# Attention over 77 words: softmax per row with turned probabilities, in place of softmax per column

### What is the reference?

```python
def mha(xq, ctx, wq, wk, wv, wo, bo):
    b, sq, _ = xq.shape
    sk = ctx.shape[1]
    q = (xq @ wq).reshape(b, sq, H, DH).transpose(0, 2, 1, 3)
    k = (ctx @ wk).reshape(b, sk, H, DH).transpose(0, 2, 1, 3)
    v = (ctx @ wv).reshape(b, sk, H, DH).transpose(0, 2, 1, 3)
    scores = jnp.einsum('bqhd,bkhd->bhqk', q, k) / math.sqrt(DH)
    attn = jax.nn.softmax(scores, axis=-1)
    out = jnp.einsum('bhqk,bhkd->bhqd', attn, v)
    out = out.transpose(0, 2, 1, 3).reshape(b, sq, INNER)
    return out @ wo + bo
...
x = mha(h1, h1, attn1_wq, attn1_wk, attn1_wv, attn1_wo, attn1_bo) + x
...
x = mha(h2, context, attn2_wq, attn2_wk, attn2_wv, attn2_wo, attn2_bo) + x
```

### What does the change do?

The attention over the words gets a function of its own. Scores are made once, with queries in the rows and the four tiles of 128 queries side by side (616 columns for two heads). VectorE takes the maximum per row and subtracts it, ScalarE takes the exponential, VectorE sums and inverts, GpSimd multiplies; eight transposes on TensorE then put the keys in the rows, ScalarE copies that out of PSUM, and V is weighed. Four pairs are under way at a time. Each turn of TensorE has five matmuls on zeros. There are three buffers for the weights, and the weights of the output projection are loaded in the same stage.

```diff
@@ -2329,6 +2329,174 @@
         project_out(nc, k, [wos[:, c, :] for c in range(NP3)], [oT[:, c, :] for c in range(NP3)], x, bo)
 
 
+def words_attention(nc, k, srcT, keysT, keys, w_qkv, wo, bo, x):
+
+    cnt = keys[0][0][1]
+    NP3 = NH3 // 2
+    pairs = [(n, b) for n in range(NP3) for b in range(B)]
+    NG = len(pairs)
+    FILL = 5
+    with ExitStack() as ctx:
+        w = [sbuf(ctx, nc, f"w{u}", [P, 3, P]) for u in range(3)]
+        q = [sbuf(ctx, nc, f"q{u}", [P, T]) for u in range(2)]
+        kk = [sbuf(ctx, nc, f"kk{u}", [P, cnt]) for u in range(2)]
+        V = [sbuf(ctx, nc, f"V{u}", [P, P]) for u in range(4)]
+        wos = sbuf(ctx, nc, "wos", [P, NP3, D])
+        nmax = sbuf(ctx, nc, "nmax", [P, 2, 2, TPB])
+        total = sbuf(ctx, nc, "total", [P, 2, 2, TPB])
+        prob = sbuf(ctx, nc, "prob", [P, 2, 2, TPB, cnt])
+        turned = sbuf(ctx, nc, "turned", [P, 2, 2, T])
+        oT = sbuf(ctx, nc, "oT", [P, NP3, B * T])
+        zeros = sbuf(ctx, nc, "zeros", [P, T], BF16)
+        scale = 1.0 / math.sqrt(DH3)
+
+        with stage(nc, "zeroed wo_in load0 load1 load2 made kept scored topped lowered raised summed inverted divided flipped "
+                       "flat av out") as (block, s):
+            load = (s.load0, s.load1, s.load2)
+
+            @block.sync
+            def _(e):
+                for n in range(NP3):
+                    if n >= 3:
+                        e.wait_ge(s.made, B * (n - 2))
+                    e.dma_start(w[n % 3][:], w_qkv[n]).then_inc(load[n % 3], 16)
+                    if n == 2:
+                        e.dma_start(wos[:], wo.rearrange("(c p) n -> p c n", p=P)).then_inc(s.wo_in, 16)
+                e.wait_ge(s.wo_in, 16)
+
+            @block.tensor
+            def _(e):
+
+                def project(G):
+                    n, b = pairs[G]
+                    k0 = keys[b][0][0]
+                    e.wait_ge(load[n % 3], 16 * (n // 3 + 1))
+                    if G:
+                        e.wait_ge(s.kept, 3 * G)
+                    e.matmul(k.ps[:, 0, :], w[n % 3][:, 0, :], srcT[:, b * T:(b + 1) * T], start=True, stop=True)
+                    e.matmul(k.ps[:, 1, 0:cnt], w[n % 3][:, 1, :], keysT[:, k0:k0 + cnt], start=True, stop=True,
+                             skip_group_check=True)
+                    e.matmul(k.ps[0:cnt, 1, P:2 * P], keysT[:, k0:k0 + cnt], w[n % 3][:, 2, :], start=False, stop=True,
+                             skip_group_check=True).then_inc(s.made, 1)
+
+                def score(G):
+                    e.wait_ge(s.kept, 3 * G + 2)
+                    if G:
+                        e.wait_ge(s.lowered, G)
+                    for i in range(TPB):
+                        for a in range(2):
+                            head = slice(DH3 * a, DH3 * (a + 1))
+                            mm = e.matmul(k.ps[:, 2 + a, i * cnt:(i + 1) * cnt], q[G % 2][head, i * P:(i + 1) * P],
+                                          kk[G % 2][head, :], start=(i == 0), stop=True, skip_group_check=True)
+                    mm.then_inc(s.scored, 1)
+
+                def flip(G):
+                    e.wait_ge(s.divided, G + 1)
+                    if G:
+                        e.wait_ge(s.flat, G)
+                    for a in range(2):
+                        for i in range(TPB):
+                            mm = e.transpose(k.ps[0:cnt, 4 + a, i * P:(i + 1) * P], prob[:, G % 2, a, i, :], k.ident)
+                    mm.then_inc(s.flipped, 1)
+
+                def weigh(G):
+                    e.wait_ge(s.flat, G + 1)
+                    e.wait_ge(s.kept, 3 * G + 3)
+                    if G:
+                        e.wait_ge(s.out, G)
+                    for a in range(2):
+                        mm = e.matmul(k.ps[DH3 * a:DH3 * a + DH3, 6, :], V[G % 4][0:cnt, DH3 * a:DH3 * a + DH3],
+                                      turned[0:cnt, G % 2, a, :], start=True, stop=True, skip_group_check=True)
+                    mm.then_inc(s.av, 1)
+
+                e.wait_ge(s.zeroed, 1)
+                for G in range(-2, NG + 1):
+                    if G + 2 < NG:
+                        project(G + 2)
+                    if 0 <= G + 1 < NG:
+                        score(G + 1)
+                    for _ in range(FILL):
+                        e.matmul(k.ps[:, 7, :], zeros[:, 0:P], zeros[:], start=True, stop=True)
+                    if 0 <= G < NG:
+                        flip(G)
+                    if G >= 1:
+                        weigh(G - 1)
+
+            @block.scalar
+            def _(e):
+
+                def keep(G):
+                    e.wait_ge(s.made, G + 1)
+                    if G >= 2:
+                        e.wait_ge(s.scored, G - 1)
+                    e.activation(q[G % 2][:], k.ps[:, 0, :], ACT.Copy).then_inc(s.kept, 1)
+                    e.activation(kk[G % 2][:], k.ps[:, 1, 0:cnt], ACT.Copy).then_inc(s.kept, 1)
+                    if G >= 4:
+                        e.wait_ge(s.av, G - 3)
+                    e.activation(V[G % 4][0:cnt, :], k.ps[0:cnt, 1, P:2 * P], ACT.Copy).then_inc(s.kept, 1)
+
+                def raise_(G):
+                    e.wait_ge(s.lowered, G + 1)
+                    e.activation(prob[:, G % 2], prob[:, G % 2], ACT.Exp, scale=scale).then_inc(s.raised, 1)
+
+                def flatten(G):
+                    e.wait_ge(s.flipped, G + 1)
+                    if G >= 2:
+                        e.wait_ge(s.av, G - 1)
+                    e.activation(turned[0:cnt, G % 2], k.ps[0:cnt, 4:6, :], ACT.Copy).then_inc(s.flat, 1)
+
+                for G in range(-2, NG + 1):
+                    if G + 2 < NG:
+                        keep(G + 2)
+                    if 0 <= G + 1 < NG:
+                        raise_(G + 1)
+                    if 0 <= G < NG:
+                        flatten(G)
+
+            @block.vector
+            def _(e):
+
+                def lower(G):
+                    at = k.ps[:, 2:4, 0:TPB * cnt].rearrange("p a (i n) -> p a i n", n=cnt)
+                    e.wait_ge(s.scored, G + 1)
+                    e.tensor_reduce(nmax[:, G % 2], at, AX.X, ALU.max, negate=True).then_inc(s.topped, 1)
+                    e.wait_ge(s.topped, G + 1)
+                    if G >= 2:
+                        e.wait_ge(s.flipped, G - 1)
+                    e.tensor_tensor(prob[:, G % 2], at, nmax[:, G % 2].unsqueeze(3).to_broadcast([P, 2, TPB, cnt]),
+                                    ALU.add).then_inc(s.lowered, 1)
+
+                def sum_up(G):
+                    e.wait_ge(s.raised, G + 1)
+                    if G >= 2:
+                        e.wait_ge(s.divided, G - 1)
+                    e.tensor_reduce(total[:, G % 2], prob[:, G % 2], AX.X, ALU.add).then_inc(s.summed, 1)
+                    e.wait_ge(s.summed, G + 1)
+                    e.reciprocal(total[:, G % 2], total[:, G % 2]).then_inc(s.inverted, 1)
+
+                def keep_out(G):
+                    n, b = pairs[G]
+                    e.wait_ge(s.av, G + 1)
+                    e.tensor_copy(oT[:, n, b * T:(b + 1) * T], k.ps[:, 6, :]).then_inc(s.out, 1)
+
+                e.memset(zeros[:], 0.0).then_inc(s.zeroed, 1)
+                for G in range(-2, NG + 2):
+                    if 0 <= G + 1 < NG:
+                        lower(G + 1)
+                    if G >= 2:
+                        keep_out(G - 2)
+                    if 0 <= G + 1 < NG:
+                        sum_up(G + 1)
+
+            @block.gpsimd
+            def _(e):
+                for G in range(NG):
+                    e.wait_ge(s.inverted, G + 1)
+                    e.tensor_tensor(prob[:, G % 2], prob[:, G % 2], total[:, G % 2].unsqueeze(3).to_broadcast([P, 2, TPB, cnt]),
+                                    ALU.mult).then_inc(s.divided, 1)
+        project_out(nc, k, [wos[:, c, :] for c in range(NP3)], [oT[:, c, :] for c in range(NP3)], x, bo)
+
+
 def glu_net(nc, k, nT, w, x, rows):
 
     W = lambda n: part(w, CROSS3, n)
@@ -2449,7 +2617,7 @@
             layer_norm(nc, k, z, nT, col(0, 0), col(0, 1))
             attention3(nc, k, nT, nT, own, A["a1qkv"], A["a1wo"], R("bo1"), z)
             layer_norm(nc, k, z, nT, col(1, 0), col(1, 1))
-            attention3(nc, k, nT, g_("ctxT"), [[(b * S, S)] for b in range(B)], A["a2qkv"], A["a2wo"], R("bo2"), z)
+            words_attention(nc, k, nT, g_("ctxT"), [[(b * S, S)] for b in range(B)], A["a2qkv"], A["a2wo"], R("bo2"), z)
             layer_norm(nc, k, z, nT, col(2, 0), col(2, 1))
             glu_net(nc, k, nT, w, z, rows)
         add_stream(nc, x, z)
```

### What does the profiler show before the change?

The page is one execution under the profiler, slowest core; times in us unless marked ns, Lnnn a source line. Parts: engine busy times, 40 slices in busy tenths (PEclk is TensorE's granted clock), DMA queues, the critical chain, the costliest instruction groups (busy, mean ns, idle before and its releaser), DMA issues. The chain is left out here.

```text
span 4992.7 us, 88759 instructions
## 1 busy us (share of the span) xinstructions
PE 4213.4 (84%) x25255; PEld 2688.7 (54%) x25606; DVE 3516.2 (70%) x17560; ACT 2256.3 (45%) x7321; POOL 377.2 (8%) x306
## 2 busy tenths in 40 slices
PE   8999999999999998578888888888733696997879
PEld 6888888888888886423333333333322453333346
DVE  7888888888888886566777777777544594443335
ACT  4555555555555554245555555555522121331213
POOL 0000000000000000111111111111001001331000
PEclk9999999999999998788888888888865697996569
DMA  0000000000000000122222222222000010000001
GB/s 28 2 2 2 2 2 2 2 2 2 2 2 2 2 2 22 39 57 58 49 53 48 53 50 46 50 46 47 16 5 3 15 35 25 12 8 16 15 5 34
DMA packets 82327, 106.84 MB, mean 21 GB/s; under 512 B 26096, under 2 KB 75435, under 8 KB 79916
## 3 DMA queue, kind: packets, MB, share of 16 engines
q1 hardware_dynamic: 81899, 101.85, 8.5%
HBM read 70.74 MB, written 30.26 MB: 20 GB/s over the span
## 5 line engine op out<-in xcount | busy, mean ns | idle before, releaser
L287 DVE CUSTOM_DVE_ANT_0 I-219junk<-I-215encw,I-218expo,I-227rec 128x77 f32<-128x77 f32 x3072 | 941.7, 357 | 6.3
L1315 DVE TENSOR_REDUCE I-41383nmax<-ps 128x1 f32<-128x512 f32 x768 | 501.4, 685 | 218.0 <-PE ps L984 211.4
L1203 ACT ACTIVATE I-41386prob<-ps 128x512 f32<-128x512 f32 x768 | 428.4, 596 | 227.5 <-PE ps L1021 145.3
L265 ACT ACTIVATE I-217tanh_s<-ps 128x77 f32<-128x77 f32 x1024 | 242.2, 237 | 594.2 <-PE ps L245 594.2
L245 PE MATMUL ps<-I-212hist,I-49small 128*128 128x77 f32 x2048 | 456.4, 304 | 41.1 <-DVE I-212hist L323 40.8
L245 PEld LDWEIGHTS ps<-I-212hist,I-49small 128*128 128x128 f32 x2048 | 305.1, 188 | 297.4 <-DVE I-212hist L323 297.2
L251 PE MATMUL ps<-I-217tanh_s,I-49small 128*128 128x77 f32 x2048 | 454.6, 304 | 0.0
L984 PE MATMUL ps<-I-41377kS,I-41376qS 96*128 96x512 bf16 x768 | 332.1, 458 | 128.5 <-DVE I-41383nmax L1315 58.1
L247 PE MATMUL ps<-I-212hist,I-216uh_h 128*128 128x128 f32 x2048 | 439.8, 296 | 0.0
L252 PE MATMUL ps<-I-212hist,I-49small 128*128 128x128 f32 x2048 | 439.8, 296 | 0.0
L273 ACT ACTIVATE I-223hh<-I-229gate_t,I-228pre,I-222rh 128x1 f32<-128x1 f32 x1024 | 395.5, 386 | 84.6
(11 more groups left out here) (508 smaller groups left out, 7568.5 us busy)
## 6 DMA issues: line engine op xcount, KB each, us to landing
I-41376qS<-parts SPq DMA_DIRECT2D x24, 768.0 KB, 7.7
parts<-I-41395room SPq DMA_DIRECT2D x36, 384.0 KB, 2.5
parts<-I-41395room SPq DMA_DIRECT2D x36, 256.0 KB, 2.3
I-41377kS<-parts SPq DMA_DIRECT2D x12, 768.0 KB, 8.1
parts<-I-41395room SPq DMA_DIRECT2D x36, 128.0 KB, 1.8
I-49small<-in_layers SPq DMA_DIRECT2D x6, 768.0 KB, 9.0
I-41376qS<-I-41385mrow SPq DMA_DIRECT2D x192, 2.0 KB
I-41376qS<-I-41392crow SPq DMA_DIRECT2D x192, 2.0 KB
```

The lines of the kernel that those rows point to most:

```text
L287: return e.tensor_tensor_reduce(junk[:, 2 * g + b, :], encw[:, g, b, :], expo[:, b, :], inv[:, b:b + 1], rec[:, b, g:g + 1], ALU.mult, ALU ...
L1203: e.activation(prob[:, tau % 2, j, :], k.ps[:, b, :], ACT.Exp, scale=scale).then_inc(free[b], 1)
L1315: e.tensor_reduce(nmax[:, U % HG, i, j:j + 1], k.ps[:, use[0], :], AX.X, ALU.max, negate=True).then_inc(free[use[0]], 1)
```

### What were the times without the change?

| | |
|---|---|
| median of 3 runs | 4986.73 us (4986.18 to 4992.08) |
| the profiled execution | 4994.57 us |
| span of its profile | 4992.7 us |
| TensorE (PE) busy | 4213.4 us (84%) |
| VectorE (DVE) busy | 3516.2 us (70%) |
| ScalarE (ACT) busy | 2256.3 us (45%) |
| GpSimd (POOL) busy | 377.2 us (8%) |
| mean granted TensorE clock | 0.883 |
| the stage of the change, first projection to first matmul of the output projection | 4557.84 to 4771.97 us |

### Faster or slower?

Run time went down by 2.2%.

| | before | after |
|---|---|---|
| median, same chip (4 runs each) | 4989.4 us | 4876.3 us |
| ratio, 95% interval | | 0.978 (0.9768 to 0.9793) |
| span of the profiled execution | 4992.7 us | 4885.5 us |
| mean granted TensorE clock | 0.883 | 0.899 |
| TensorE's wait for loads ahead of the first projection | 9.49 us | 4.34 us |

The kernel is 113.1 us faster. In the two profiled executions the stage with its loads went from 9.49 + 214.13 = 223.6 us to 4.34 + 103.88 = 108.2 us, 115.4 us less, so all of the gain lies where the change acts. (What lies ahead of the stage is the same code in all seven profiles here, and yet the stage starts anywhere from 4545.5 to 4562.3 us, so it is compared by its own length and not by the difference of the spans.)

The account below looks back on a forecast made before the run. TensorE's order of work, mostly at the low clock, was taken as the bound. Two pairs at the low clock 24, fourteen at 6.4 make 90, loading and ends 10: about 124 us in place of 223, so 4886 us, range 4868 to 4928.

Parts of the forecast that it names:

- the main reason: Attention over words: TensorE's order of work bounds it, mostly at the low clock (0.56), maxima waiting behind a 3.36 us reciprocal.
- what bounds a turn: Sixteen pairs of the changed attention: TensorE's work per pair, 11.8 us at the low clock, about 6.4 at the high.
- what differs is one long wait per pair: Old attention over words, against the equally busy attention before it: 2.56 us wait for maxima per pair, clock 0.56 against 0.99.
- TensorE hardly waits, so the clock should rise after the first pairs: Changed attention: some 7 us of other TensorE work covers the 5.4 us softmax chain, so the clock rises after first pairs.
- The sum: Whole stage with loading and ends: about 124 us in place of 223.
- the first term: Start of the changed attention: two pairs at the low clock, 24 us.
- the second: Remaining pairs of the changed attention: fourteen at 6.4 us make 90 us.
- the third: Loading and ends of the changed stage: 10 us.
- the transposes: Eight added transposes per pair on TensorE: 2.5 us at the low clock.
- GpSimd's product: Added multiplication of 616 columns on GpSimd: about 1.4 us, by the 2.34 us for 1024.
- The softmax chain of a pair: Maximum, subtraction, exponential, sum and GpSimd between a pair's scores and its transposes: about 5.4 us.
- The way to the other side: Clock stays low, transposes and GpSimd chain cost more: 14.5 us per pair with ends, about 5005 us; slower 0.03.

### Why was the prediction right?

The prediction was 4886 us (4868 to 4928), faster with 0.94; the kernel takes 4876.3 us against 4989.4. The direction and the main reason held: a long reciprocal and a low clock of TensorE were the cost. The terms of the sum missed in both directions, and what bounds a turn, which is one pass of TensorE's loop and one pair of heads, was not named rightly.

**The main cause is a wait and the low clock that goes with it.** In the old layout VectorE took the reciprocal of a 128 x 512 tile in 3.36 us once per pair, between the sums over the keys and the maxima of the next pair; TensorE waited up to 2.65 us for that, and its granted clock was 0.56 over the pairs. Two runs size this from opposite sides. The old kernel with a copy (0.69 us) in place of the reciprocal and zero matmuls in its remaining waits had a clock of 0.98 and was 68.0 us faster. The new kernel with an idle reciprocal of the same size put back on VectorE had a clock of 0.74 and was 70 us slower, which left it only 39.6 us (4986.29 to 4946.65) ahead of the kernel before. So some 70 of the 113 us are the reciprocal together with the low clock.

**The clock and the reciprocal, one at a time.** Ten zero matmuls per pair in that wait of the old kernel, nothing else changed, brought the clock from 0.56 to 1.00 and made the kernel 37.4 us faster. The copy in place of the reciprocal, without zeros, gave 36.2 us. Both together gave 68.0 us. The ratios of these runs have intervals of some 8 us to either side.

**The step "what differs is one long wait per pair" was read too simply.** The wait for the maxima is long in three pairs only:

```profile
PE ps L2139 <- DVE I-65069nmax L2273: 13.8, 14, 2.6
```

```profile
4665.95 0.59 PE L2139 MATMUL ps<-I-65074identb,I-65069nmax 128*2 128x128 bf16 x8 [0.52 <-DVE I-65069nmax L2273]
```

These are rows of the kernel before; the first gives the total, the number and the longest: 14 waits between 4580 and 4755 us come to 13.8 us. Three of them are 2.56 to 2.65 us, the other eleven 0.52 to 0.62, as in the second row. In most pairs TensorE is at the low clock, works nearly as long as VectorE, and a pair takes 13.1 us. The long waits stand where the clock had risen within a pair (0.50, 0.66, 0.60 and 0.50 in four stretches of 13 us from 4649 on, with the wait of 2.56 us ending at 4677.62): TensorE then arrives early, waits, and is at the low clock behind the wait (0.58 us for the turned maxima, 0.39 at the high). So all three long waits ended a stretch at the high clock, but each was that long only because the clock had risen. What holds the clock down in the pairs with waits of 0.5 and 0.7 us is not shown.

**The rest, about 42 us** (4918.3 to 4876.3), is the new layout and its loads. At the high clock a pair of the old layout with the copy and the zeros takes 7.97 us, of the new 6.01: sixteen times 1.96 is 31 us, for what the new layout does not have: second scoring, added maxima, sums by matmul. These were not taken apart. Loading the output weights beside the first pairs and not ahead of them took TensorE's wait for loads from 9.49 to 4.34 us, 5 us more. The 6 us that remain lie at the ends of the stage; in part they are the start, where the old layout with copy and zeros stayed at 0.50 for 17.7 us and the new for about six.

**The step "TensorE hardly waits, so the clock should rise after the first pairs"** came true, and sooner: the clock was at its high level some six us behind the first projection, not after two pairs of 12 us. But it holds in this form only with the zeros. With the zeros taken out of the new kernel the wait ahead of weighing is 1.40 us, the clock falls in every second turn (0.88 in the mean), and the kernel takes 4885.9 us, 9.6 us more (12.6 us by the length of the stage). And the old kernel with a copy for its reciprocal waited never more than 0.8 us, and still had a clock of 0.70. "Hardly waits" was too loose a condition, and the prediction gave the zeros no part in it.

**The sum.** Forecast: two pairs at the low clock 24 us, fourteen at 6.4 us make 90, 10 for loading and ends, 124 us in all in place of 223. Measured: 108.2 us in place of 223.6. The first two turns took 8.7 us (projections at 4561.10 and 4565.85, the third at 4569.80): 4.9 us of them were at the low clock, and while the loop fills they have no transposes and no weighing. The fourteen turns behind them took 82.3 us, 5.9 each. Loading (4.34) and the end behind the last of these turns (12.9) took 17.2. So the first term was 15 us too high, the second 8 too high and the third 7 too low. Of the smaller terms, the transposes, put at 2.5 us at the low clock, so about half that at the high, take 1.04 us at the high clock, and GpSimd's product, put at 1.4 us, takes 1.22.

**What bounds a turn was not named rightly.** The prediction added up TensorE's work, 6.4 us at the high clock. That work is 5.64 us, and a wait of 0.37 makes it 6.01. The trace shows a loop through VectorE: scores, maximum, subtraction, the copy of an earlier pair's output, weighing, projection, scores. The new kernel without its zeros shows it: with 1.1 us less on TensorE a turn at the high clock is still 6.00 us. That 6.4 came out near 6.01 was partly luck. The softmax chain of a pair, put at 5.4 us, takes 4.75 (from the maximum at 4606.68 to the end of GpSimd's product at 4611.43) and ended in time, as forecast.

**The way to the other side**, a clock that stays low, did not come about; the new kernel with the idle reciprocal came closest, at 4946.65 us.

### What carries over to other kernels?

Where TensorE waits once per round for a neighbour, price the wait twice: for its own length, and for the work at half clock that goes with it. Zero matmuls in the wait are a cheap test of the second price (37 us here), and where another engine sets the round anyway they cost nothing (turns of 6.01 us with them and 6.00 without); but look for the operation behind the wait, since here taking out a wide reciprocal as well was worth another 31 us (68.0 against 37.4). Read the wait in every round, not in one: the same wait was 0.52 us at the low clock and 2.56 at the high. Reduce before inverting: eight columns per row take 0.20 us where the spread-out 512 take 3.36.

### What did the runs show of the hardware that was not expected?

- The share of time in which TensorE is busy does not tell its clock. It was busy for 18.73 of 20 us at a clock of 0.50 (the old kernel with a copy, no wait over 0.8 us), and for 105.43 of 120 us at 1.00 (the old kernel with zeros). In the old kernel the first attention, 88% busy, ran at 0.99, and the second, 87% busy, at 0.56. Nor does the longest wait tell it: the old kernel with zeros kept 1.00 with waits up to 0.73 us, and the old kernel with a copy had 0.70 in the mean with waits up to 0.78. Which pattern of short waits or of work lets the clock fall is left open here, and so is whether zero matmuls raise it by filling a wait or by what they are in themselves.
- Under a regular wait the clock can alternate from round to round: with 1.40 us in each turn of the new kernel, turns of 6.00 and 7.63 us followed each other.
- A reciprocal on VectorE took 1.745 us for 256 columns (in the first attention) and 3.358 for 512, 6.3 ns for each further column, where a copy of 512 took 0.69 us in all. The Trainium skill, "VectorE: DVE Perf Modes", section "First, the fixed hardware budget", says that the reciprocal is an iterated divide in hardware; no run here shows how it is carried out. The rows of the kernel before:

```profile
L2279 DVE RECIPROCAL I-62545inv<-ps 128x256 f32<-128x256 f32 x32 | 55.7, 1745 | 12.2 <-PE ps L2148 12.2
L2279 DVE RECIPROCAL I-65072inv<-ps 128x512 f32<-128x512 f32 x14 | 47.0, 3358 | 111.2 <-PE ps L2148 111.2
```
